# batch_normed: the sum of x2 and the scaled h moved to TensorE, the scaling to VectorE, with eight slots and eight banks

## What was changed

`batch_normed` is rewritten. VectorE scales and shifts h with one `tensor_scalar`. For each of the four blocks of 128 nodes TensorE does two matmuls against the identity into the same part of a bank, the first with the scaled h, the second with x2, which is added there. The tile z and its semaphore are gone; h and x2 have semaphores of their own. Load slots and banks become eight, y four; the lags become 5 and 3 on ScalarE, 4 and 2 on VectorE, 8 for the stores.

```diff
@@ -2097,71 +2097,71 @@
                 dve.tensor_tensor(bn_c[:, :], bet_c[:, :], bn_c[:, :], ALU.subtract)
 
     def batch_normed():
-
+        XS = 8
         with ExitStack() as ctx:
             ph = Phase(ctx, "bn")
             ln = LayerNorm(ph)
-            hin, xin = ph.pair("h", [P, GRP], n=4), ph.pair("x", [P, GRP], n=4)
-            y, z, xout = ph.pair("y", [P, GRP]), ph.pair("z", [P, GRP]), ph.pair("xout", [P, GRP], n=4)
-            loaded, scaled, summed = ph.sems("loaded", 4), ph.sem("scaled"), ph.sem("summed")
-            turned, stored = ph.sem("turned"), ph.sems("stored", 4)
+            hin, xin = ph.pair("h", [P, GRP], n=XS), ph.pair("x", [P, GRP], n=XS)
+            y, xout = ph.pair("y", [P, GRP], n=4), ph.pair("xout", [P, GRP], n=4)
+            loaded_h, loaded_x = ph.sems("loaded_h", XS), ph.sems("loaded_x", XS)
+            scaled, turned, stored = ph.sem("scaled"), ph.sem("turned"), ph.sems("stored", 4)
             block = ctx.enter_context(nc.Block())
 
             @block.sync
             def _(sp):
                 def loads(q):
-                    load(sp, q, hin[q.r][:, :], slab_of(hnt, q.t), loaded[q.r], scaled, 4)
-                    load(sp, q, xin[q.r][:, :], slab_of(x2t, q.t), loaded[q.r], summed, 4)
+                    s = q.d % XS
+                    load(sp, q, hin[s][:, :], slab_of(hnt, q.t), loaded_h[s], scaled, XS)
+                    load(sp, q, xin[s][:, :], slab_of(x2t, q.t), loaded_x[s], turned, XS)
 
                 over_groups(sp, [
                     (0, loads),
-                    (6, lambda q: store(sp, q, group_of(t_x3[0:NPAD, :], q.t), xout[q.r][:, :], ln.applied,
-                                        stored))])
+                    (8, lambda q: store(sp, q, group_of(t_x3[0:NPAD, :], q.t), xout[q.r][:, :], ln.applied,
+                                        stored))], XS)
                 all_stored(sp, stored)
 
             @block.scalar
             def _(act):
-                def scale(q):
-                    act.wait_ge(loaded[q.r], q.m * 32 + 32)
-                    if not is_first(q.t):
-                        act.wait_ge(summed, q.t - 1)
-                    act.activation(y[q.u][:, :], hin[q.r][:, :], ACT.Identity, bias=bn_c[:, 0:1],
-                                   scale=bn_a[:, 0:1]).then_inc(scaled, 1)
-
                 def apply(q):
                     if not is_first(q.t, 4):
                         act.wait_ge(stored[q.r], q.m * 16)
-                    ln.normalise(act, q, xout[q.r], bank[q.r])
-
-                over_groups(act, [(0, scale), (2, lambda q: ln.root(act, q)), (3, apply)])
+                    ln.normalise(act, q, xout[q.r], bank[q.d % XS])
+
+                over_groups(act, [(5, apply), (3, lambda q: ln.root(act, q))], XS)
 
             @block.tensor
             def _(pe):
-                def turn(q):
-                    pe.wait_ge(summed, q.t + 1)
-                    if not is_first(q.t, 4):
-                        pe.wait_ge(ln.applied, q.t - 3)
+                def join(q):
+                    s = q.d % XS
+                    pe.wait_ge(scaled, q.t + 1)
+                    pe.wait_ge(loaded_x[s], q.use(XS) * 16 + 16)
+                    if not is_first(q.t, XS):
+                        pe.wait_ge(ln.applied, q.t - (XS - 1))
                     for b in range(BLK):
-                        last = pe.transpose(bank[q.r][:, b * P:(b + 1) * P], z[q.u][:, b * P:(b + 1) * P],
-                                            ident[:, :])
+                        f = slice(b * P, (b + 1) * P)
+                        pe.matmul(bank[s][:, f], y[q.r][:, f], ident[:, :], start=True, stop=False,
+                                  skip_group_check=True)
+                        last = pe.matmul(bank[s][:, f], xin[s][:, f], ident[:, :], start=False, stop=True,
+                                         skip_group_check=True)
                     last.then_inc(turned, 1)
 
-                over_groups(pe, [(1, turn)])
+                over_groups(pe, [(1, join)], XS)
 
             @block.vector
             def _(dve):
-                def add(q):
-                    dve.wait_ge(scaled, q.t + 1)
-                    if not is_first(q.t):
-                        dve.wait_ge(turned, q.t - 1)
-                    dve.tensor_tensor(z[q.u][:, :], y[q.u][:, :], xin[q.r][:, :], ALU.add)\
-                       .then_inc(summed, 1)
+                def scale(q):
+                    s = q.d % XS
+                    dve.wait_ge(loaded_h[s], q.use(XS) * 16 + 16)
+                    if not is_first(q.t, 4):
+                        dve.wait_ge(turned, q.t - 3)
+                    dve.tensor_scalar(y[q.r][:, :], hin[s][:, :], bn_a[:, 0:1], bn_c[:, 0:1], ALU.mult, ALU.add)\
+                       .then_inc(scaled, 1)
 
                 def gauge(q):
                     dve.wait_ge(turned, q.t + 1)
-                    ln.take_stats(dve, q, bank[q.r])
-
-                over_groups(dve, [(0, add), (1, gauge), (2, lambda q: ln.invert(dve, q))])
+                    ln.take_stats(dve, q, bank[q.d % XS])
+
+                over_groups(dve, [(0, scale), (4, lambda q: ln.invert(dve, q)), (2, gauge)], XS)
 
 
     def combine():
```

## What the kernel has to compute

```python
mean = jnp.mean(h_new, axis=0)
var = jnp.var(h_new, axis=0)
h = gamma * (h_new - mean) * jax.lax.rsqrt(var + BN_EPS) + beta
x = _layernorm(x + h, axis=-1)      # x is x2 in the kernel, the result x3
```

## Where the time went without the edit

| | |
|---|---|
| time, median of 3 runs | 5544.85 us (5539.6 to 5549.26) |
| the profiled execution: its time, its span | 5548.76 us, 5547.0 us |
| mean granted TensorE clock | 0.932 of full speed |
| TensorE matmul, VectorE, ScalarE, GpSimd busy | 86%, 70%, 50%, 54% of the span |
| first load of `batch_normed` issued | 4736.04 us |
| its first and last scaling of h begin | 4739.4 us, 4988.5 us |
| its last VectorE instruction before `combine` | about 4994 us |

### Its profile

How to read it: one execution, slowest core, us unless ns; L and a number is a source line. 1 busy time by engine, 2 the same in 40 slices (tenths; PEclk the granted TensorE clock), 3 DMA queues, 4 the chain that set the end, 5 groups by cost and what they waited for, 6 DMA issues and landing times. The chain is left out here.

```text
span 5547.0 us, 105377 instructions
## 1 busy us (share of the span) xinstructions
PE 4744.4 (86%) x27509; PEld 3749.1 (68%) x27509; DVE 3861.5 (70%) x11930; ACT 2782.1 (50%) x6703; POOL 3017.4 (54%) x2962
## 2 busy tenths in 40 slices
PE   4499996666799989999999997898799999447887
PEld 4488885555688867777777775777566666227887
DVE  8577775776688855555555554788688888885766
ACT  3644444656333322222222222788677777793545
POOL 0077765777677743333334333777466664007776
PEclk9999998777899989999999998999899999558999
DMA  4889994554577754444444443788877775784554
GB/s 149 274 246 275 273 270 142 151 147 147 177 237 238 236 170 151 153 154 150 150 147 153 152 153 92 223 250 249 245 221 222 222 225 181 261 294 132 153 148 141
DMA packets 551178, 1075.23 MB, mean 194 GB/s; under 512 B 110995, under 2 KB 118202, under 8 KB 547962
## 3 DMA queue, kind: packets, MB, share of 16 engines
q1 hardware_dynamic: 451194, 854.46, 46.5%
q0 software_dynamic: 99840, 219.14, 16.0%
HBM read 712.24 MB, written 360.98 MB: 193 GB/s over the span
## 5 line engine op out<-in xcount | busy, mean ns | idle before, releaser
L841 POOL DMA_INDIRECT s_rows<-t_h,s_index x416 | 525.4, 1263 | 831.5 <-DVE s_index L834 730.5
L841 POOL DMA_INDIRECT cb_rows<-t_x,cb_index x416 | 395.7, 951 | 451.4 <-DVE cb_index L834 327.7
L841 POOL DMA_INDIRECT g_rows<-t_x,g_index x416 | 425.9, 1024 | 384.9 <-issue 366.5
L841 POOL DMA_INDIRECT at_rows<-t_m,at_index x416 | 435.6, 1047 | 299.1 <-DVE at_index L834 189.8
L841 POOL DMA_INDIRECT s_rows<-t_v,s_index x416 | 405.1, 974 | 211.4 <-issue 120.4
L841 POOL DMA_INDIRECT s_rows<-t_x,s_index x416 | 420.5, 1011 | 154.8 <-issue 117.9
L841 POOL DMA_INDIRECT g_rows<-t_h,g_index x416 | 403.1, 969 | 171.1 <-issue 124.7
L905 PE MATMUL bank<-s_onehot,s_hi 128*128 128x80 f32 (+9 forms) x1758 | 436.7, 288 | 48.8 <-DVE s_lo L876 26.6
L1724 DVE TENSOR_TENSOR s_rout<-bank,s_x 128x512 f32<-128x512 f32 x98 | 67.9, 693 | 587.1 <-PE bank L1668 587.1
L905 PE MATMUL bank<-g_onehot,g_rows 128*128 128x80 f32 (+9 forms) x1172 | 299.6, 420 | 199.5 <-DMA g_rows<-t_h,g_index 193.5
L905 PE MATMUL bank<-s_onehot,s_lo 128*128 128x80 f32 (+9 forms) x1758 | 431.0, 285 | 0.0
(11 more groups left out here) (334 smaller groups left out, 13011.1 us busy)
## 6 DMA issues: line engine op xcount, KB each, us to landing
s_scale<-inv_d SPq DMA_DIRECT2D x196, 256.0 KB
t_h<-s_hout SPq DMA_DIRECT2D x98, 512.0 KB
s_own<-t_h SPq DMA_DIRECT2D x98, 512.0 KB
t_m<-s_mout SPq DMA_DIRECT2D x98, 264.0 KB
at_own<-t_m SPq DMA_DIRECT2D x98, 264.0 KB
t_x<-so_x SPq DMA_DIRECT2D x98, 256.0 KB, 4.7
g_own<-t_x SPq DMA_DIRECT2D x98, 256.0 KB
g_scale<-dinv_d SPq DMA_DIRECT2D x98, 256.0 KB
```

The costliest lines, as they stand in the source:

```text
L841: pool.indirect_dma_start(out=self.rows[:, self.ring(q) + k, :], out_offset=None, in_=self.table[0:NPAD, :], in_offset=bass.IndirectOffset ...
```

## Timing with the edit

The kernel needs nearly the same time, 0.35% less.

The changed kernel took 5526.07 us (median of 8 runs, 5521.03 to 5533.9), the kernel before on the same chip 5544.36 us (8 runs, 5536.28 to 5552.22). The ratio is 0.9965 with a 95% interval of 0.9956 to 0.9974: faster by 18.3 us, or 0.35%.

The account below looks back on a forecast made before the run. In batch_normed it took ScalarE's scaling as the bound before and the transfers after. From 2.57 to 2.44 us a group, 97 x 0.13 = 12.6 us less, about 1 given back, it predicted 5533 us, range 5522 to 5548.

Parts of the forecast that it names:

- ScalarE sets the order, at 820 ns of scaling and 1.51 us of applications a group: In batch_normed before the change, ScalarE, busy 69.0 of 75 us, sets the pace; moving the scaling leaves it about 1.75 us.
- VectorE needs about 2.1 us and 0.2 of waits for its own results: VectorE's load per group in the changed batch_normed: 2.26 less 0.1 to 0.2 us, plus 0.2 of waits.
- A tensor_scalar on 512 columns costs at most 0.63 us, against 0.69 for the add: VectorE's new instruction in batch_normed, its limit taken from the rate of 344 columns at 422 ns; the add was 692 ns.
- the 0.1 to 0.2 that the sum took: Saving in us a group on VectorE in batch_normed from exchanging the add for a tensor_scalar, subtracted from 2.26 us.
- TensorE will win back its full clock and not be the bound: In batch_normed, eight matmuls take 1.79 us a group at full clock, 3.6 at half; saturation should raise the clock.
- The rival, 40% of the stage at half clock and 5567 us: TensorE's clock stays low in stretches of batch_normed, 3.6 us a group there, 2.8 mean, 22 us more; slower had chance 0.12.
- The transfers become the bound, at 2.39 us a group or more: In the changed batch_normed the DMA engines set the pace: 2.57 x 0.93 = 2.39 us a group at least, 2.44 expected.
- the ceiling of 304/0.93 = 327 GB/s: Highest DMA rate allowed for batch_normed, from 304 GB/s at a busy share of 0.93.
- The 2.44 us that the sum used: Expected time a group in the changed batch_normed, with transfers as bound; 97 x 0.13 = 12.6 us less in all.
- The deeper buffers: Eight load slots and banks in batch_normed; the prediction's sum has no term for them.

## Looking back

### Why the prediction was right, with two wrong steps

The main cause of the measured outcome is that VectorE's own step got shorter, from 2.52 to 2.31 us inside the loop. Averaged over the stage, with the turns of the loop and the first groups, the step went from 2.568 to 2.363 us. Times 97 that is 19.9 us, of a stage that got 19.3 us shorter and a kernel that got 18.3 us faster. VectorE was the bound before and is the bound after. Two runs of the old kernel show the first half: with three quarters of the small aggregations taken off VectorE it took 5524.26 us, with half of the scaling taken off ScalarE 5542.72, and the unchanged kernel beside them took 5542.5. Two runs of the changed kernel show the second: with x2 loaded only for the first eight groups, a third of the traffic gone, a step stayed at 2.368 us, and with the scaling taken off VectorE again, and given to ScalarE, it fell to 2.16.

- **ScalarE sets the order, at 820 ns of scaling and 1.51 us of applications a group.** Wrong, and the step that failed. The prediction read 69.0 of 75 us busy as a bound. With the scaling put back on ScalarE in the changed kernel, the same six instructions a group went through in 2.16 us instead of 2.57, and the kernel took 5501.75 us, 24 us less than the change itself. The busy time was the wrong measure, because instructions of one engine overlap. In the kernel before, an application of 458 ns holds back the next one for 1.38/4 = 0.345 us; that is an overlap of 113 ns. The mean lengths of the six there, 820 + 206 + 4 x 458 ns, less 113 each, give an estimate of 2.18 us, and not the 2.53 that their summed busy times suggest; with the scaling put back they took 2.17. The Trainium skill, in "ScalarE: Activation LUTs", section "What ACT_TABLE_LOAD costs", states that back-to-back ACTIVATEs overlap by about 93 ns. This case agrees in kind and shows a little more, the 113 ns.
- **VectorE needs about 2.1 us and 0.2 of waits for its own results.** Right: 2.31 us. But the same sum for the kernel before gives 2.26 + 0.2 = 2.46, only 0.11 us below the step of 2.57, and that should have put VectorE beside ScalarE as the bound. The timeline of VectorE in the kernel before settles it: in a whole step of twelve instructions it never waits for another engine.
- **A tensor_scalar on 512 columns costs at most 0.63 us, against 0.69 for the add.** Right as a bound; it is 546 ns, and 0.46 us to the next start. The rate of the 344-column instruction that it was taken from gives a saving of at least 0.06 us; the 0.1 to 0.2 that the sum took was not worked out, and the measured 0.15 bears it out. The Trainium skill, in "VectorE: DVE Perf Modes", section "The perf-mode tier table", lets an fp32 `tensor_scalar` between SBUF tiles run two elements at a time and holds an fp32 `tensor_tensor` at one. The trace agrees in direction: 546 against 692 ns.
- **TensorE will win back its full clock and not be the bound.** Right. The granted clock was 0.50 in the whole stage before, with TensorE 42% busy. After, TensorE worked at half clock for its first groups, until about 4742.5 us, and from 4765 to 4965 us the clock stood at 1.00 with 85% busy. The rival, 40% of the stage at half clock and 5567 us, did not come.
- **The transfers become the bound, at 2.39 us a group or more.** Wrong. With a third of the traffic gone the step did not move, and the ceiling of 304/0.93 = 327 GB/s is none: 358 GB/s went through when the step fell to 2.16 us. That 2.39 lies beside VectorE's 2.36 is luck. The 2.44 us that the sum used were too long by 0.08 us, or 7.5 us over the stage, and this is why 5533 was forecast and 5526 measured.
- **The deeper buffers.** The prediction gave them nothing, and that holds: alone on the old kernel they took 5544.46 us, and with four slots and banks the changed kernel took 5523.7.

The outcome was right, then, and partly by luck: both limits of the argument, ScalarE before and the transfers after, were the wrong ones, and each happened to lie close to VectorE's step (2.57 beside 2.52, 2.39 beside 2.36). The move of the add to TensorE is the part that pays. Without the scaling on VectorE the rewritten stage is worth 41 us (5543.01 to 5501.75), with it 18. These figures hold the new order of the stages too, which no run took apart from the move. The scaling landed on the engine that was already the bound.

What bounds the stage at 2.16 us no run tested; ScalarE had no idle time there, and the DMA share was 1.00. The trace speaks for ScalarE. After the first groups it waited for no load, all but three of its steps lasted 2.17 to 2.19 us, and the lengths of its six instructions in the kernel before gave 2.18.

### What to carry to other kernels

When several engines of a pipelined stage are each busy for about 90%, look for the one that waits for nobody: write out one step of its timeline, from start to start, and see whether the idle time in it has another engine's name. Busy time overstates an engine whose instructions overlap, and understates one that waits for its own results. Work should move to the engine with slack in that measure; a pair of moves should be judged one by one, since the second can eat half of what the first brings.

### What the runs showed of the hardware

- Where ScalarE is never idle, the length that the trace gives an instruction grows: the scaling has a mean of 1373 ns in the changed kernel with the scaling put back, where it costs 0.71 us from start to start, and 820 ns in the kernel before, where ScalarE waits in between.
- A busy share of the DMA engines near 1 says little of how much more they can move: 0.93 at 304 GB/s, 0.97 at 328 and 1.00 at 358 in the same stage, with two loads and a store of 256 KB a group each time. The Trainium skill, in "DMA: Bandwidth & Descriptors", section "Specifications", puts the HBM limit of one core at about 358 GB/s. The fastest run here moved 358 over 75 us, and no run shows whether more would go.
- In the changed kernel the trace has 784 records each for the 392 matmuls of y and of x2, two records a matmul, where the kernel before has 392 for its 392 transposes. At the full clock they start 0.11 us apart, which makes an estimate of 16 x 0.11 = 1.8 us a group. Adding x2 during the turn cost the stage little, since TensorE had the most room before (31.9 of 75 us busy): VectorE waited for it for 3.8 us in all, in nine waits.
- The same instructions of VectorE follow each other faster behind the loop than in it: 2.31 against 2.52 us a step before the change, 2.16 against 2.31 after it. A turn of the loop, every eight groups, adds a further idle stretch of 0.4 us on VectorE in both kernels (4.0 us in ten stretches before, 3.8 in nine after).
